# Products with x2 in two row tiles of 64, columns ordered by example, and the second dense layer in another bank

## The diff under test

The columns of a tile of x0 and x1 are now ordered by example and then component, where they were ordered by component and then example. An example's 16 components are then 16 neighbouring partitions of x2, and partitions 0 to 63 hold the first four examples, 64 to 127 the last four. Each half of the partitions needs only its own four examples' columns: the diagonal block is 128 x 4 x 40, and the product is two matmuls of 64 x 128 by 64 x 160, one for each half, into `s_ps` and `pair_ps`. ScalarE copies each bank by itself. A mask of the new form is summed from the identity by VectorE at the start.

As `pair_ps` now holds products with x2, the second dense layer goes to `turn_ps`; with it the turn of x0 moves from step 13 to 15 in one slot of four, the last dense layer from step 35 to 37, and some waits change.

```diff
--- before.py
+++ after.py
@@ -53,14 +53,15 @@
 Z0_AT = (2, 4, 7, 9, 12, 14, 15)
 X1_AT = tuple(h + 1 for h in Z0_AT)
 X1_HI_AT, X1_LO_AT, SUM0_AT = 17, 18, 19
-XC_AT = 13
+
+XC_AT = (13, 15, 13, 13)
 
 
 
 OUT2_AT = range(11, 27)
 H1_AT, H1_ACT_AT = range(27, 27 + H1 // 128), 31
 H2_AT, H2_ACT_AT = range(32, 32 + H2 // 128), 34
-Y_AT = 35
+Y_AT = 37
 
 
 
@@ -123,7 +124,8 @@
         sel_sb = sb("sel_sb", [128, SEL_COLS], bf16)
         sel_a = sel_sb[:, SEL_A:SEL_A + 3 * F0]
         eye_sb = sb("eye_sb", [128, 128 + SB])
-        mask = eye_sb[:, 128:128 + SB]
+
+        mask = sb("mask", [128, SB // 2])
         w0_sb = sb("w0_sb", [3 * F0, T0, MAPS])
         w1_hi = sb("w1_hi", [128, 4 * FG, MAPS], f32r)
         w1_lo = sb("w1_lo", [128, 4 * FG, MAPS], f32r)
@@ -158,7 +160,7 @@
         sums = sb("sums", [128, 2, 4, MAPS])
         pace = sb("pace", [128, 1, FH], i32)
         x2t = sb("x2t", [128, 2, SUBS, MAPS])
-        diag_sb = sb("diag_sb", [128, 2, SB, F0 + 1])
+        diag_sb = sb("diag_sb", [128, 2, SB // 2, F0 + 1])
 
         s_sb = sb("s_sb", [128, 4 * FG, BT])
         out0 = sb("out0", [128, B])
@@ -174,6 +176,8 @@
         turn_ps = bank("turn_ps")
         s_ps = bank("s_ps")
         first_banks = [pair_ps, s_ps]
+
+        s_banks = [s_ps, pair_ps]
         w1_banks = v_ps + a_ps
 
         consts_in = sem("consts_in")
@@ -203,6 +207,7 @@
         w1_hi_ready = sem("w1_hi_ready")
         w1_lo_ready = sem("w1_lo_ready")
         pads_ready = sem("pads_ready")
+        mask_ready = sem("mask_ready")
 
         a_done = sem("a_done")
         a_ready = sem("a_ready")
@@ -348,6 +353,7 @@
                         .then_inc(first_in[n], 16)
             pool.wait_ge(ids_in, 32)
             pool.wait_ge(consts_in, 48)
+            pool.wait_ge(mask_ready, 1)
 
             def gather(pair, step):
 
@@ -378,8 +384,8 @@
                             pool.wait_ge(s_done, before - 1)
                         nc.gpsimd.tensor_tensor(
                             diag_sb[:, s % 2, :, :],
-                            x0c[:, (k - 1) % 4, s:s + 1, :].broadcast_to([128, SB, F0 + 1]),
-                            mask.rearrange("p (b a) -> p b a", a=1).broadcast_to([128, SB, F0 + 1]),
+                            x0c[:, (k - 1) % 4, s:s + 1, :].broadcast_to([128, SB // 2, F0 + 1]),
+                            mask[:, :].rearrange("p (b a) -> p b a", a=1).broadcast_to([128, SB // 2, F0 + 1]),
                             ALU.mult).then_inc(diag_ready, 1)
                     if k % 2 == 1 and h == GATHER_AT + 1 and exists(t, k + 3):
 
@@ -398,7 +404,7 @@
             def turn_out(n):
 
                 act.wait_ge(turned, n + 1)
-                nc.scalar.activation(x0t[:, n, :].rearrange("p (s d b) -> p d s b", s=SUBS, d=D),
+                nc.scalar.activation(x0t[:, n, :].rearrange("p (s b d) -> p d s b", s=SUBS, d=D),
                                      turn_ps[:, :].rearrange("p (d s b) -> p d s b", d=D, s=SUBS),
                                      ACT.Copy).then_inc(x0t_ready, 1)
 
@@ -428,10 +434,14 @@
                         s = copy_at.index(h)
                         act.wait_ge(s_done, tile_of(t, k - 1, s) + 1)
                         at = (k - 1) % PER_BT * CB + s * SB
-                        nc.scalar.activation(s_sb[:, 0:F0 + 1, at:at + SB].rearrange("p f b -> p b f"),
-                                             s_ps[:, 0:SB * (F0 + 1)].rearrange("p (b f) -> p b f", b=SB),
-                                             ACT.Copy).then_inc(s_ready, 1)
-                    if h == XC_AT + 1 and exists(t, k + 1):
+                        for half in range(2):
+                            b0 = at + half * SB // 2
+                            last = nc.scalar.activation(
+                                s_sb[:, 0:F0 + 1, b0:b0 + SB // 2].rearrange("p f b -> p b f"),
+                                s_banks[half][:, 0:SB // 2 * (F0 + 1)].rearrange("p (b f) -> p b f", b=SB // 2),
+                                ACT.Copy)
+                        last.then_inc(s_ready, 1)
+                    if h == XC_AT[k % PER_BT] + 1 and exists(t, k + 1):
                         act.wait_ge(x0c_done, 4 * t + k + 2)
                         if not isinstance(t, int) or 4 * t + k + 1 >= 4:
 
@@ -448,7 +458,7 @@
                         act.wait_ge(turned, 4 * t + k + 2 + part + 1)
                         for q in range(2):
                             last = nc.scalar.activation(
-                                x0t[:, (k + 2 + q) % 4, :].rearrange("p (s d b) -> p d s b", s=SUBS, d=D)
+                                x0t[:, (k + 2 + q) % 4, :].rearrange("p (s b d) -> p d s b", s=SUBS, d=D)
                                 [:, D // 2 * part:D // 2 * (part + 1), :, :],
                                 turn_ps[:, :].rearrange("p (d q s b) -> p d q s b", d=D // 2, q=2, s=SUBS)
                                 [:, :, q, :, :], ACT.Copy)
@@ -471,7 +481,7 @@
                     if step == H2_ACT_AT:
                         act.wait_ge(h2_done, tile + 1)
                         for m in range(H2 // 128):
-                            last = nc.scalar.activation(h2_sb[:, m, :], pair_ps[:, m * BT:(m + 1) * BT], ACT.Relu,
+                            last = nc.scalar.activation(h2_sb[:, m, :], turn_ps[:, m * BT:(m + 1) * BT], ACT.Relu,
                                                         bias=bt2_sb[:, m:m + 1])
                         last.then_inc(h2_ready, 1)
                     if step == Y_AT + 1:
@@ -539,6 +549,9 @@
                                             w1_hi[:, 4 * lo + r:4 * hi:4, :].bitcast(fp32),
                                             ALU.subtract).then_inc(w1_lo_ready, 1)
 
+            dve.wait_ge(consts_in, 48)
+            nc.vector.tensor_reduce(mask[:, :], eye_sb[:, 0:128].rearrange("p (h b r) -> p b h r", h=2, r=D),
+                                    axis=AX.XY, op=ALU.add).then_inc(mask_ready, 1)
             dve.wait_ge(pads_ready, 4)
             split_first(0)
             dve.wait_ge(w0_in, 32)
@@ -631,7 +644,7 @@
                         at = (4 * t + k + 1) * CB
                         nc.vector.tensor_reduce(
                             out0[:, bass.ds(at, CB)].rearrange("p (s b) -> p s b", s=SUBS),
-                            x1_ps[:, :].rearrange("p (s d b) -> p s b d", s=SUBS, d=D),
+                            x1_ps[:, :].rearrange("p (s b d) -> p s b d", s=SUBS, d=D),
                             axis=AX.X, op=ALU.add).then_inc(sum0_done, 1)
                     if k % 2 == 0 and k > -2 and h in SPLIT_AT and exists(t, k + 2):
                         split_pair(2 * t + (k + 2) // 2, SPLIT_AT.index(h))
@@ -737,13 +750,13 @@
                             pe.wait_ge(sum0_done, 4 * t + k + 1)
                         nc.tensor.matmul(x1_ps[:, :], w0_sb[0:rows, q, :], z0_sb[0:rows, q % 2, :],
                                          start=(q == 0), stop=(q == T0 - 1)).then_inc(x1_step, 1)
-                    if h == XC_AT and exists(t, k + 1):
+                    if h == XC_AT[k % PER_BT] and exists(t, k + 1):
 
                         pe.wait_ge(x0t_ready, x0t_events(t, k + 1))
                         if k != -1:
                             wait_x0_turned(t, k)
                         if tile is not None and k == 1:
-                            pe.wait_ge(h1_ready, tile + 1)
+                            pe.wait_ge(h2_ready, tile + 1)
                         if k == 2 and (not isinstance(t, int) or t > 0):
                             pe.wait_ge(y_ready, t)
                         for s in range(SUBS):
@@ -753,8 +766,9 @@
                         mm.then_inc(x0c_done, 1)
                     if h == HALVES - 1 and exists(t, k + 2):
                         pe.wait_ge(x0t_ready, x0t_events(t, k + 2))
-                        if tile is not None and k == 1:
-                            pe.wait_ge(h2_ready, tile + 1)
+                        if exists(t, k - 1):
+
+                            pe.wait_ge(s_ready, tile_of(t, k - 1, SUBS - 1) + 1)
                         nc.tensor.matmul(pair_ps[0:3 * F0, :], sel_a, x0t[:, (k + 2) % 4, :],
                                          start=True, stop=True).then_inc(a_done, 1)
                     if step is not None and step in OUT2_AT:
@@ -786,12 +800,10 @@
                     if step is not None and step in H2_AT:
                         m = H2_AT.index(step)
                         if m == 0:
+
                             pe.wait_ge(h1_ready, tile + 1)
-                            if exists(t, k + 1):
-
-                                pe.wait_ge(a_ready, 4 * t + k + 2)
                         for q in range(H1 // 128):
-                            mm = nc.tensor.matmul(pair_ps[:, m * BT:(m + 1) * BT], wt2_sb[:, q, m * 128:(m + 1) * 128],
+                            mm = nc.tensor.matmul(turn_ps[:, m * BT:(m + 1) * BT], wt2_sb[:, q, m * 128:(m + 1) * 128],
```

(13 more changed lines are left out.)

## The program it belongs to

```python
x0 = inputs
xk = inputs
outs = []
for W in filters:                                  # three, 128 maps each
    z = jnp.einsum('bfd,bgd->bfgd', x0, xk).reshape(b, f * g, d)
    cur = jnp.einsum('bpd,pm->bmd', z, W)
    outs.append(cur)
    xk = cur
result = jnp.concatenate(outs, axis=1)
z = jnp.sum(result, axis=-1)                       # over the 16 components
...
h = jnp.concatenate([z, dense_ctx], axis=1)
h = jnp.maximum(h @ W_top1 + b_top1, 0.0)          # 400 -> 512
h = jnp.maximum(h @ W_top2 + b_top2, 0.0)          # 512 -> 256
y = h @ W_top3
```

## The kernel as it stood

| | |
|---|---|
| time before, median of 3 runs | 760.86 us (756.68 to 761.75) |
| the profiled execution | 759.93 us, its span 758.1 us |
| PE busy | 689.9 us, 91% |
| DVE busy | 622.4 us, 82% |
| ACT busy | 487.8 us, 64% |
| POOL busy | 253.5 us, 33% |
| chain that ended last | PE 52%, DVE 29%, issue 12%, ACT 3% |
| products with x2 (L845) | 128 passes, 46.0 us of PE |
| diagonal blocks (L379) | 64, 65.9 us of POOL, 1030 ns each |
| copies of the products (L431) | 64, 774 ns each (median) |

### Its profile

One profiled execution on the slowest core, in us unless ns is written; L12 is line 12 of the kernel. 1 busy time (PEld: TensorE's weight loads), 2 busy tenths in 40 slices (PEclk: granted clock), 3 DMA queues, 4 the chain that ended last, 5 costly groups with the idle time before them and its releaser, 6 DMA issues.

```text
span 758.1 us, 12253 instructions
## 1 busy us (share of the span) xinstructions
PE 689.9 (91%) x3327; PEld 494.1 (65%) x3327; DVE 622.4 (82%) x1409; ACT 487.8 (64%) x1659; POOL 253.5 (33%) x247
## 2 busy tenths in 40 slices
PE   0779999999999989999999899999999999999977
PEld 0346667666767867666767666666666777667756
DVE  0549999999998867999998656999999875999960
ACT  0246768677775647767776436768776655867851
POOL 6760717148413317127402404405821000210110
PEclk9969999999999999999999999999999999999989
DMA  3741121203020200203020210211211020020000
GB/s 76 274 138 30 29 62 21 69 3 90 3 85 4 75 14 8 82 2 90 5 80 7 59 35 3 53 35 34 60 32 56 1 83 2 27 59 1 2 0 1
DMA packets 23422, 33.96 MB, mean 45 GB/s; under 512 B 7815, under 2 KB 10615, under 8 KB 22966
## 3 DMA queue, kind: packets, MB, share of 16 engines
q1 hardware_dynamic: 18230, 31.84, 13.7%
q0 software_dynamic: 5120, 1.29, 1.9%
HBM read 9.13 MB, written 0.00 MB: 12 GB/s over the span
## 4 chain that ended last, share of the span: by engine, by line
PE 52%; DVE 29%; issue 12%; ACT 3%; POOL 1%; DVEq 1%; DMA 1%; SPq 0%; ACTq 0%; POOLq 0%
DVE sums L621 13%; PE x_ps L738 10%; PE v_ps L713 6%; PE v_ps L715 5%; PE v_ps L714 5%; PE s_ps L766 5%; PE a_ps L715 4%; PE a_ps L714 4%; PE a_ps L713 4%; DVE z_sb L594 3%; DVE scaled L564 2%; DVE sums L569 2%; PE s_ps L845 2%; DVE scaled L554 2%; DVE scaled L560 1%
## 5 line engine op out<-in xcount | busy, mean ns | idle before, releaser
L419 ACT ACTIVATE scaled<-a_ps,x0c 128x128 f32<-128x128 f32 x1216 | 351.1, 383 | 204.5 <-PE a_ps L715 201.3
L621 DVE SCALAR_TENSOR_TENSOR sums<-v_ps,x0c,sums 128x128 f32<-128x128 f32 x768 | 215.4, 341 | 50.0 <-PE v_ps L715 49.7
L379 POOL TENSOR_TENSOR diag_sb<-x0c,eye_sb 128x320 f32<-128x320 f32 x64 | 65.9, 1030 | 351.9 <-PE s_ps L845 351.6
L713 PE MATMUL v_ps<-w_hi,x_hi 128*128 128x512 f32 x320 | 175.5, 548 | 4.7 <-DVE w_lo L537 2.4
L363 POOL DMA_INDIRECT e_sb<-in_tables,ids_now x140 | 162.0, 1157 | 40.5 <-issue 39.1
L738 PE MATMUL x_ps<-z_sb,w_sb 117*128 117x512 f32 (+1 forms) x210 | 114.6, 627 | 17.2 <-DVE z_sb L594 15.8
L715 PE MATMUL v_ps<-w_hi,x_lo 128*128 128x512 f32 x320 | 127.3, 398 | 0.0
L714 PE MATMUL v_ps<-w_lo,x_hi 128*128 128x512 f32 x320 | 127.0, 397 | 0.0
L713 PE MATMUL a_ps<-w_hi,x_hi 128*128 128x512 f32 (+1 forms) x320 | 124.0, 388 | 0.0
L714 PE MATMUL a_ps<-w_lo,x_hi 128*128 128x512 f32 (+1 forms) x320 | 123.5, 386 | 0.0
L715 PE MATMUL a_ps<-w_hi,x_lo 128*128 128x512 f32 (+1 forms) x320 | 123.2, 385 | 0.0
(11 more groups left out here) (77 smaller groups left out, 650.6 us busy)
## 6 DMA issues: line engine op xcount, KB each, us to landing
b_sb<-a_sb SPq DMA_DIRECT2D x300, 78.0 KB
w_sb<-in_w SPq DMA_DIRECT2D x1, 2496.0 KB
e_sb<-in_tables,ids_now POOLq DMA_INDIRECT x140
s_sb<-in_w SPq DMA_DIRECT2D x2, 1024.0 KB, 6.2
wt_sb<-in_wt SPq DMA_DIRECT2D x1, 768.0 KB
s_sb<-in_w SPq DMA_DIRECT2D x1, 512.0 KB, 8.1
wt_sb<-in_wt SPq DMA_DIRECT2D x1, 512.0 KB
w_raw<-in_w0a SPq DMA_DIRECT2D x1, 409.5 KB
```

The source lines that it names most:

```text
L379: nc.gpsimd.tensor_tensor(diag_sb[:, s % 2, :, :], x0c[:, (k - 1) % 4, s:s + 1, :].broadcast_to([128, SB, F0 + 1]), mask.rearrange("p (b a ...
L419: last = nc.scalar.activation(scaled[:, s % 2, to, j, :], bank[:, j * MAPS:(j + 1) * MAPS], ACT.Copy, scale=x0c[:, k % 4, s, lo + j:lo + j ...
L621: nc.vector.scalar_tensor_tensor(out=sums[:, s % 2, j, :], in0=v_ps[n % 2][:, j * MAPS:(j + 1) * MAPS], scalar=x0c[:, k % 4, s, lo + j:lo ...
L713: nc.tensor.matmul(to, high, w_high, start=True, stop=False)
```

## Measured

Slower: a run takes 1.2% more time than it did.

The changed kernel takes 770.22 us (median of 10 runs, 768.69 to 770.88) against 760.74 us for the kernel before (10 runs, 756.64 to 764.87). The ratio is 1.0124, 95% interval 1.0100 to 1.0148: about 9.5 us slower. The forecast was 756 us.

A forecast was written before the change was run, and what follows sets the result against it. The prediction took TensorE to bound slots that carry the dense layers and VectorE the slots before, with ScalarE slack; 760.9 us less 2 us (TensorE) and 3 us (VectorE) gave 756 us, range 748 to 763 us.

The forecast's parts named there:

- 8 us more over the kernel, inside its idle time: ScalarE's copy of the product with x2: one of 0.77 us becomes two of perhaps 0.45 us, 8 us more, hidden.
- a gain of 0.05 us for each product with x2: TensorE: about 0.2 us gained, 0.15 us lost per product; 3 us over 64, perhaps 2 us in slots TensorE bounds.
- the pairing of passes on two row tiles: TensorE's product with x2: four passes of about 0.135 us, run in pairs, take 0.27 us instead of 0.54 us.
- the price of a switch, 0.15 us: TensorE's change of tile size around each product with x2, claimed to lose 0.15 us.
- 6 to 9 us of engine time back by a smaller block on GpSimd, 3 us of it in the end: VectorE's reduction steps beside GpSimd's halved diagonal block: 0.1 to 0.15 us back in each of 64 tiles.
- The moved dense layer and the later turn of x0, given nothing: Both were said to wait for work that is long done, so no time was counted for them.
- The sum of 756 us: Whole kernel: 760.9 us less 2 us for TensorE and 3 us for VectorE.
- The fastest case, 746 us: Whole kernel if both terms, TensorE's and VectorE's, come out in full: 746 us.
- The way to a slower kernel that was named: Unpaired passes and 0.3 us switches add 19 us of TensorE time, half exposed: 770 us; slower by over 1%: 0.11.

## Review

### Why the prediction was wrong

The main cause of the measured outcome is ScalarE's copy of the turned x0 into `x0t`. With the columns ordered by example, that copy still walks component by component and so writes its bf16 elements 32 B apart: 256 of them take 1.44 us, where they took 0.41 us when they went out in runs of eight neighbours. 28 such copies raise ScalarE's time in them from 9.7 to 33.3 us. They come in pairs at two steps near the end of every second slot, and the second pair stands shortly ahead of the product that begins a later chunk's first layer: TensorE stood idle at that product 9.5 us in all, up to 1.6 us at a time, and 2.0 us more at other products behind these copies. Before, no matmul waited for them, only a weight load, for 1.6 us in all. The two start-up copies, 2.30 us where they took 0.60 us, put the first groups off by 3.6 us; with only these two left slow the kernel took 0.9962 of the kernel before, against 0.9948 with all copies fast, a difference of about 1 us that is not clear of the noise. Putting only the order of the elements within the copies right, with every other part of the change in place, brought 770.2 us (1.0124 of the kernel before) to 755.2 us (0.9948). That is 13.4 us, more than the whole loss of 9.5 us. Putting only a strided order (steps of 16 B, 1.49 us a copy) into the kernel before took it to 1.0223 (1.0148 to 1.0298). Either way the copies alone account for the loss.

Of the Trainium skill, the page "SBUF — State Buffer", in "Door 1: The DMA port swizzle", says that SBUF has lines of 16 bytes and that each access that crosses into a new line pays a penalty. By that rule, both slow orders, with steps of 32 B and 16 B, enter a new line with every element; the measured copies agree (1.44 and 1.49 us against 0.41 us). No run here tried a step within a line, so the size of the line is not shown by them.

Point by point:

- ScalarE, "8 us more over the kernel, inside its idle time": this is the step that failed. The prediction counted only the copies of the products with x2, which the change splits in two. It left out the other copy that the diff edits, of `x0t`, though the new column order changes the step of its writes. ScalarE's work rose by 24.7 us (487.8 to 512.5), and not inside its idle time: ScalarE was taken to have slack because it was busy 31 and 25 us in two stretches of 40 us, but at the end of a slot TensorE's next product waits for just these copies. The split copies, which it did count, were no cost: they start 0.23 us apart and end 0.76 us after the first start, as the single one of 0.77 us did, and with fast copies of x0 ScalarE is at 487.8 us, as before the change.
- TensorE, a gain of 0.05 us for each product with x2: the pairing of passes on two row tiles was right: both matmuls of a pass start together. The size was off. The two pairs of passes stand 0.24 us apart and not 0.135 us, for the first pair starts at 114.81 us, the weights of the second begin to load at 114.91 us and its matmuls at 115.05 us. Together with the change of tile size the product took 1.14 us from the matmul in front to the second one behind, where it had taken 1.00 us: here 0.14 us lost and not 0.05 us gained (in 36 such places 1.13 against 1.00 us by the medians). Where a burst on 64-row tiles stood in front already, in three places, the product gained: 1.18 against 1.25 us. The prediction had read the price of a switch, 0.15 us, from a piece of 1.05 us on the chain at 415.62 us; a piece of the same length stands at 412.13 us with no burst of 64-row matmuls before it, so that row did not show the price. The page "TensorEngine Tiling (Array Packing)" of the Trainium skill, in "Key Properties", says that changing the tiling mode drains TensorE; the trace agrees, with 0.33 us to the first 64-row matmul against a pitch of 0.23 us. In the kernel's time this loss does not show: with the copies of x0 made fast, the kernel with row tiles took 755.2 us, and with one full product of 128 rows, one bank and the large block again 757.9 us.
- VectorE, 6 to 9 us of engine time back by a smaller block on GpSimd, 3 us of it in the end: the mechanism was right. With the block doubled again and nothing else changed, two reduction steps went from 0.70 to 0.73 and 0.74 us, 4.6 us of VectorE in these two lines, and its busy time as a whole from 615.8 to 623.4 us, 7.6 us, as foretold. The 3 us in the end are not shown: the kernel with the large block took 0.9962 (0.9942 to 0.9982) of the kernel before, the one with the small block 0.9948 (0.9922 to 0.9973), about 1 us apart and not clear of the noise.
- The moved dense layer and the later turn of x0, given nothing: right. Alone they gave 1.0007 of the kernel before.
- The sum of 756 us is near what the change gives without the slow copies (755.2 us beside 758.1 us, a gain of 0.5%, 0.3 to 0.8%), with the term for TensorE's product of another sign, so that the nearness is in part luck. The fastest case, 746 us "if both terms come out in full", does not follow from the terms given: 3 us and 6 to 9 us leave 749 to 752 us. The way to a slower kernel that was named (passes that don't pair, switches of 0.3 us) is not the one that came.

What stays open: which share of the 0.5% that the change is worth with fast copies is VectorE's, TensorE's, or due to having two banks, and what the slow start by itself costs.

### What to carry to other kernels

A change of layout touches every instruction that writes or reads the tile, not only the one it is made for: list them all, and write down for each the step of its innermost dimension before and after. When a layout is turned, an engine's copy can keep its writes neighbouring and take the step on the PSUM side instead; here that was free (0.41 us either way). An engine with a third of its time idle (ScalarE was busy 67% of the span) is still on the path wherever an in-order queue waits for one of its instructions, so its slack has to be read at that place and not from its share of the span.

### What the runs showed of the hardware

- ScalarE writing bf16 from PSUM: 256 and 512 elements written in runs of neighbours took 0.40 (the shortest) and 0.60 us, (597 - 400) / 256 = 0.8 ns for each element more; with a step of 32 B they took 1.27 (the shortest) and 2.30 us, (2304 - 1270) / 256 = 4.0 ns for each. A step of 16 B was as slow (1.32 the shortest).
- A read of PSUM with a step of 256 B cost ScalarE nothing in these copies: 0.41 us.
- fp32 matmuls on two row tiles of 64 with a bank each run side by side, in both passes; what halving the columns should give (0.54 to 0.27 us) is eaten by the 0.24 us from one pair of passes to the next and by the change of tile size at both ends (1.13 us against 1.00 us from the matmul in front to the second one behind; 1.18 against 1.25 us where 64-row matmuls stood in front).
- ScalarE's two copies of 160 columns, from two banks, overlap: 0.76 us for both, though each shows 0.47 and 0.53 us.
